# A product-key index search over 24 places in place of 128, with the x keys reordered

### What does this kernel compute?

```python
sim = jnp.einsum('btphn,hkpn->pbthk', q, keys)
sx, ix = jax.lax.top_k(sim[0], k)          # k = 8 of 128
sy, iy = jax.lax.top_k(sim[1], k)
all_scores = (sx[..., :, None] + sy[..., None, :]).reshape(b, t, h, k * k)
all_idx = (ix[..., :, None] * nk + iy[..., None, :]).reshape(b, t, h, k * k)
scores, pos = jax.lax.top_k(all_scores, k)
indices = jnp.take_along_axis(all_idx, pos, axis=-1)
de = down_embed[indices]                   # down_embed has 2048 = 16 * 128 rows
ue = up_embed[indices]
ew = jnp.einsum('btd,bthkd->bthk', hidden_states, de)
ew = jax.nn.silu(ew) * jax.nn.softmax(scores, axis=-1)
experts_states = jnp.einsum('bthk,bthkd->btd', ew, ue)
```

### Which lines change?

The x keys are handed to the kernel with keys 16 to 127 first and keys 0 to 15 last. The x scores of a row now lie in 136 places: the 128 scores, and behind them the eight maxima that MAX8 writes. FIND_INDEX8 of the x side reads the last 24 of these: keys 0 to 15, then the eight maxima. A maximum that is one of the first 16 keys is found at that key's index; any other is found among the maxima, at a place of 16 or more, which the clamp treats alike. The y side still scans 128 places. The x scores have room for all four tiles of a block, the y scores two buffers as before.

```diff
+XR = NK + K
-        sim = sb("sim", [P, 2, 2 * H * NK])
-        top = sb("top", [P, 2, TPB * H, K])
+        sim = sb("sim", [P, TPB * H * XR + 2 * H * NK])
+        top_y = sb("top_y", [P, TPB * H, K])
...
+        sim_x = sim[:, 0:TPB * H * XR].rearrange("p (m k) -> p m k", k=XR)
+        sim_y = sim[:, TPB * H * XR:].rearrange("p (o h k) -> p o h k", o=2, h=H)
+        top_x = sim_x[:, :, NK:XR]
...
-                    act.copy(sim[:, t % 2, j * 512:(j + 1) * 512], stream[:, bank(f"sims {t}", j), :]).then_inc(sim_out, 1)
+                    keys = stream[:, bank(f"sims {t}", j), :].rearrange("p (h k) -> p h k", h=H)
+                    act.copy(sim_y[:, t % 2] if j else sim_x[:, t * H:(t + 1) * H, 0:NK], keys).then_inc(sim_out, 1)
...
-                views = [(top[:, s, t * H + h, :], idx_y[:, t * H + h, :] if s else idx_x[:, t * H + h, 1:1 + K],
-                          sim[:, t % 2, (s * H + h) * NK:(s * H + h + 1) * NK]) for s in range(2) for h in range(H)]
-                for best, _, keys in views:
-                    dve.max(best, keys).then_inc(top_d, 1)
+                rows = range(t * H, t * H + H)
+                views = [(top_x[:, m], idx_x[:, m, 1:1 + K], sim_x[:, m, NK - NA:XR]) for m in rows]
+                views += [(top_y[:, m], idx_y[:, m, :], sim_y[:, t % 2, m - t * H]) for m in rows]
+                for m in rows:
+                    dve.max(top_x[:, m], sim_x[:, m, 0:NK]).then_inc(top_d, 1)
+                for m in rows:
+                    dve.max(top_y[:, m], sim_y[:, t % 2, m - t * H]).then_inc(top_d, 1)
                 wait_apart(dve, top_d, 64 * n + 16 * t + 2 * H)
                 for best, where, keys in views:
                     dve.max_index(where, best, keys).then_inc(top_d, 1)
...
-                x, y = top[:, 0], top[:, 1]
+                x, y = top_x, top_y
...
+    keys = np.asarray(L0_ffn_keys).transpose(2, 0, 3, 1).reshape(2, H * 32, NK)
+    keys = np.stack([np.concatenate([keys[0][:, NA:], keys[0][:, :NA]], axis=1), keys[1]])
...
-        "keys_t": c(np.asarray(L0_ffn_keys).transpose(2, 0, 3, 1).reshape(2, H * 32, NK)),
+        "keys_t": c(keys),
```

More of the change, by code:

```diff
@@ L271, in by_tile @@
             return ap.rearrange("p (t d) -> p t d", t=TPB)
[L273 to L276, removed]
+        sim_x = sim[:, 0:TPB * H * XR].rearrange("p (m k) -> p m k", k=XR)
+        sim_y = sim[:, TPB * H * XR:].rearrange("p (o h k) -> p o h k", o=2, h=H)
+        top_x = sim_x[:, :, NK:XR]
+        z_buf = by_tile(sim[:, 0:512])
+        z_t = sim[:, 512:1024]
+        e_q = by_tile(sim[:, 1024:1536])
+        y_buf = [by_tile(sim[:, 1536:2048]), by_tile(x_t[:])]
         spare = sg[:].rearrange("p b a t -> p (b a t)")
```

### Where does the old version spend its time?

How to read it: one execution, slowest core, us unless ns; L and a number is a source line. 1 busy time by engine, 2 the same in 40 slices (tenths; PEclk the granted TensorE clock), 3 DMA queues, 4 the chain that set the end, 5 groups by cost and what they waited for, 6 DMA issues and landing times.

```text
span 2114.0 us, 57329 instructions
## 1 busy us (share of the span) xinstructions
PE 1663.4 (79%) x21680; PEld 1478.4 (70%) x21680; DVE 1988.5 (94%) x6804; ACT 900.6 (43%) x1488; POOL 1083.7 (51%) x624
## 2 busy tenths in 40 slices
PE   2887878788787888877887587888778787888877
PEld 1776767677777777777887376777667676777777
DVE  7999999999999999977887799999999999999994
ACT  2443444444444444425666434434344444443432
POOL 7554554545554545466664354445455455454543
PEclk7899999999999999999999789999999999999998
DMA  4000000000000000000000001111111111000111
GB/s 139 22 21 22 22 22 22 22 22 22 7 19 21 22 22 22 22 21 1 0 0 1 1 22 26 27 27 27 27 27 27 27 27 27 12 22 22 27 27 31
DMA packets 34115, 48.88 MB, mean 23 GB/s; under 512 B 4528, under 2 KB 14896, under 8 KB 33712
## 3 DMA queue, kind: packets, MB, share of 16 engines
q1 hardware_dynamic: 33840, 45.11, 8.8%
HBM read 7.34 MB, written 4.19 MB: 5 GB/s over the span
## 4 chain that ended last, share of the span: by engine, by line
DVE 75%; issue 12%; PE 6%; POOL 3%; ACT 2%; DVEq 1%; DMA 0%; SPq 0%; POOLq 0%; ACTq 0%
DVE hot_b L1040 13%; DVE top L951 8%; DVE idx_y L954 6%; DVE idx_x L954 6%; DVE sg L1049 5%; DVE pos L974 4%; DVE rank_y L984 4%; DVE bclamp L1006 3%; DVE vw L1033 3%; DVE pair L961 3%; DVE score L971 2%; PE gate L342 2%; DVE pick L979 2%; DVE hot_a L1023 2%; DVE value L967 2%
## 5 line engine op out<-in xcount | busy, mean ns | idle before, releaser
L869 POOL TENSOR_TENSOR sg<-sg,g_sb 128x1024 f32<-128x1024 f32 x128 | 371.9, 2906 | 560.8 <-ACT g_sb L745 560.8
L623 PE MATMUL acc<-upw,sg 128*128 128x128 f32 x4096 | 499.9, 282 | 122.7 <-POOL sg L869 122.7
L623 PEld LDWEIGHTS acc<-upw,sg 128*128 128x128 f32 x4096 | 484.4, 198 | 133.4 <-issue 133.4
L609 PE MATMUL gate<-vbd,hot_b 128*128 128x64 f16 x8192 | 303.5, 202 | 162.8 <-DVE sg L1049 69.0
L609 PEld LDWEIGHTS gate<-vbd,hot_b 128*128 128x128 f16 x8192 | 294.6, 104 | 182.9 <-issue 145.8
L584 PE MATMUL stream<-xs,down 128*128 128x128 f16 x2048 | 354.4, 220 | 53.6 <-ACT sim L733 52.4
L585 PE MATMUL stream<-xs,down 128*128 128x128 f16 x2048 | 354.1, 220 | 0.0
L586 PE MATMUL stream<-xs,down 128*128 128x128 f16 x2048 | 354.1, 220 | 0.0
L739 ACT ACTIVATE sg<-stream 128x512 f32<-128x512 f32 x512 | 301.4, 600 | 121.1 <-PE stream L586 98.4
L733 ACT COPY sim<-stream 128x512 f32<-128x512 f32 x256 | 143.7, 588 | 463.2 <-PE stream L574 240.8
L1040 DVE TENSOR_TENSOR hot_b<-iota_b,b_t 128x4096 f16<-128x4096 f16 x128 | 293.0, 2308 | 0.0
(11 more groups left out here) (144 smaller groups left out, 3178.4 us busy)
## 6 DMA issues: line engine op xcount, KB each, us to landing
vbd<-vw SPq DMA_DIRECT2D x128, 192.0 KB, 3.7
vbd<-vw SPq DMA_DIRECT2D x128, 64.0 KB, 2.0
out<-x_all SPq DMA_DIRECT2D x16, 256.0 KB, 2.5
sg<-down_t SPq DMA_DIRECT2D x1, 1024.0 KB, 7.0
x_all<-x SPq DMA_DIRECT2D x1, 512.0 KB, 4.3
sg<-w_gu_t SPq DMA_DIRECT2D x1, 256.0 KB, 4.9
w_qkv<-w_qkv_t SPq DMA_DIRECT2D x1, 192.0 KB, 3.9
sg<-w_queries SPq DMA_DIRECT2D x1, 128.0 KB, 4.0
```

Of the source, the lines that this page charges most:

```text
L609: mm = pe.matmul(o, keys, vbd[:, t, :, part, g // 2, :, g % 2], start=(part == 0), stop=(part == 1))
L623: mm = pe.matmul(acc[:, t, :], sg[:, t % 2, a, :], upw[:, a, :], start=False, stop=(a == NA - 1))
L869: pool.tensor_tensor(s, s, g, ALU.mult).then_inc(sg2_d, 1)
```

### What were the times without the change?

| | |
|---|---|
| time, median of 3 runs | 2111.36 us (2110.94 to 2114.4) |
| profiled execution | 2115.83 us, span 2114.0 us |
| VectorE (DVE) busy | 1988.5 us, 94% |
| TensorE (PE) busy | 1663.4 us, 79% |
| GpSimd (POOL) busy | 1083.7 us, 51% |
| ScalarE (ACT) busy | 900.6 us, 43% |
| chain that ended last, by engine | DVE 75%, issue 12%, PE 6%, POOL 3%, ACT 2% |

### What happened to the run time?

Run time went down by 3.3%.

The changed kernel takes 2048.65 us in the median of 4 runs (2046.96 to 2051.36), against 2112.88 us for the kernel before in the same comparison: a ratio of 0.9668, 95% interval 0.9624 to 0.9713, or 64 us less. The ratio and its interval stand on the runs in the common state alone, without one of the kernel before at 2143.39 us; the quotient of the two medians is 0.970. The span of the profiled execution falls from 2114.0 to 2047.8 us.

A forecast was written before the change was run, and what follows sets the result against it. VectorE, busy for 94% of the span, was taken to bound the kernel where the change acts; three quarters of the scans' saving of about 57 us, 43 us, gave 2111 - 43 = 2068 us, range 2025 to 2102 us.

The forecast's parts named there:

- the second term: VectorE and GpSimd hold each other up, so only three quarters of the scans' saving, 43 us, was counted.
- The price of the scans: x-side index scans: 55.6 us less by 28 places, about 57 us by 24, or 0.45 us per search.
- The search before the clamp: One search in four, 14 us in all, saves nothing: GpSimd's work ahead of the clamp starts from an earlier VectorE result.
- The other three searches: Searches before the first pair sum: they give 1.35 us before it.
- the meeting at the pair sum: Pair sum starts 0.9 us before GpSimd's weighing, if GpSimd stays; up to 2.9 us more per block possible.
- this collision: One-hot comparison meets GpSimd's product, waits about 1.04 us a block, pair sum stays held: near 2117 us; slower 0.05.

The follow-up runs named there:

- all three reorderings: Changed kernel with the third weighing behind the pair sums, the dense product in the next block and the rank step first; 1991.93 us, 0.9414 of the kernel before.

### Why the change gained 64 us where 43 were forecast

The change made the kernel faster for two reasons, 2048.65 us against 2112.88 us. The x scans take 55.3 us less of VectorE (136.6 to 81.3 us). And the shorter scans bring VectorE to other moments against GpSimd. The main place is the first pair sum of the selection (L961), which VectorE starts about when GpSimd weighs the third tile of a block: before, that pair sum was held until the weighing ended in 28 of 30 blocks, after the change in 17, and its mean fell from 2.10 to 1.43 us. Of the 2.07 us that a block's period loses, 0.81 us come from the stretch with three of the four searches, 0.95 us from the stage of the pair sum and the index difference behind it, and 0.31 us from veps, an addition to 128x4 variances (L943). The forecast had the direction and the mechanism; the size of the second term was off.

**The price of the scans was right.** The forecast took 55.6 us from the scans of 28 places in the selection's search of pair sums and added about two for 24; 55.3 us was measured. The two extra were wrong: 512 scans of 24 places are busy for 81.3 us, of 28 places for 81.0 us.

**The search before the clamp gains nothing, as forecast.** The clamp (L1006) limits the picked indices, and the forecast had one of a block's four searches lost because the clamp waits for GpSimd. With the short scan in that search alone the kernel took 2117.70 us, beside 2110.68 us for the kernel before, a ratio of 1.0039 (0.9992 to 1.0086): no gain from a quarter of the saving. A block's stage with this search lost 0.38 us and the stage up to the clamp's end gained 0.39 us. With GpSimd's product of the dense layer moved out of the way the clamp fell from 2.25 to 0.215 us, so its end was set by that product and not by when VectorE came.

**The other three searches carry the gain, as forecast.** With the short scan in these three alone the kernel took 2053.52 us, near the whole change's 2048.65 us, and its blocks had a period of 54.20 us against 54.05 us.

**The mis-sized term is the meeting at the pair sum.** The forecast counted the three searches at full price, 1.35 us a block, and put what VectorE would gain by slipping ahead of GpSimd's weighing at zero, naming up to 2.9 us a block as possible. Measured over the blocks, the stretch with the three searches, from veps to the pair sum, lost 0.81 us only: the x scans in it lost 1.30 us, but one of its one-hot comparisons was held longer and gave back 0.43 us, and the y scans took 0.05 us more. The forecast had named this collision, at 1.04 us a block, as the road to a slower kernel; by its own figures the comparison, coming 0.9 us earlier, would have started 0.08 us ahead of GpSimd's product, and in the trace the product came earlier as well, so that the comparison moved from 0.82 us into the product to 0.40 us into it. The stage from the pair sum to the picks, in which no scan was shortened, lost 0.95 us, and veps 0.31 us. These two outweigh the missing 0.54 us, and the sum is 2.07 us a block in place of 1.35. That the forecast came within 20 us owes something to luck, since one term was too high and two were put at nothing. Why veps is held less often was not tested.

**That the hold at the pair sum is a cost was shown without the change.** In the kernel before, with all scans at 128 places, making GpSimd begin its weighing of the third tile after VectorE's pair sums, index difference and copy brought the pair sum from 2.10 to 0.42 us, the index difference from 1.12 to 0.28 us, and the kernel to 2053.60 us, nearly what the shorter scans gave. The changed kernel still meets the weighing in 17 of 30 blocks; the same wait in the changed kernel gave 2019.12 us. The new layout without the short scans gave 2106.35 us, the same as before within the interval of 0.9939 to 1.0037, so at most 13 of the 64 us could be its part, and nothing shows that any are.

The trace shows the hold as an instruction that grows, not as an idle engine: the pair sum takes 0.42 us or up to 2.95 us, and all but one of those over 1 us, in both kernels, end 0.28 to 0.29 us after GpSimd's weighing. The Trainium skill states the rule behind it, in "SBUF — State Buffer", section "Who interferes with whom": a VectorE instruction with two inputs in SBUF contends with a GpSimd instruction that reads SBUF, `tensor_reduce` never does on trn2, and "Issue order, not op shape, decides who blocks." The trace agrees on all three: the pair sum (two inputs) is held, the reduction of the picks keeps its 1.21 to 1.22 us in every run, and with the rank step put ahead of the first comparison of the picks it was GpSimd's product that grew, from 2.36 to 2.82 us. The clamp and veps have one input and are held too (2.25 us, and up to 2.71 us), which these three statements do not account for.

### What carries over to other kernels?

Where VectorE and GpSimd share a period, price a saving by the instruction that VectorE meets GpSimd at next: here a saving ahead of an instruction that stayed held was worth nothing, and one that let VectorE pass first was worth the hold as well. Look for instructions whose mean lies far above their shortest (here 2.10 us against 0.43 us) and end with one of the other engine; a semaphore or another place for the other engine's work can take such a hold away without saving any work. Then look who was waiting behind it: here putting the rank step first ended in waits for GpSimd's picks (13.8 to 48.6 us), and all three reorderings together in waits for TensorE's gates (28.8 to 93.9 us).

### What did the runs show beyond the forecast?

- Shortening FIND_INDEX8 stopped paying: from 128 to 28 places its busy time falls by 109 ns each (136.6 to 81.0 us over 512), from 28 to 24 places not at all (81.0 and 81.3 us).
- Equal blocks of one execution run at different periods, according to which engine comes first at veps and at the pair sum. In the kernel before, one stretch alternates between 56.2 and 56.5 us a block, with veps free in one and held in the next; in another stretch both veps and the pair sum are held in block after block and the period is 58.0 to 58.6 us. In the changed kernel a free pair sum goes with a period of 52.5 us in the mean and a held one with 55.6 us, over the 28 periods that have a veps.
- A busy share of 93% said little about VectorE's work: with the third weighing, the dense product and the rank step all moved in the changed kernel, and the same arithmetic, VectorE's busy time fell from 1909.1 to 1750.8 us.
